# Router products with the tokens as stationary operand, biases added on VectorE, and a new order of work in the token stage

**Trace summary.** The page is one execution under the profiler, slowest core; times in us unless marked ns, Lnnn a source line. Parts: engine busy times, 40 slices in busy tenths (PEclk is TensorE's granted clock), DMA queues, the critical chain, the costliest instruction groups (busy, mean ns, idle before and its releaser), DMA issues. The chain is left out here.

```text
span 2440.9 us, 37565 instructions
## 1 busy us (share of the span) xinstructions
PE 2200.6 (90%) x14710; PEld 1828.5 (75%) x14710; DVE 1470.1 (60%) x3044; ACT 910.6 (37%) x1476; POOL 489.4 (20%) x470
## 2 busy tenths in 40 slices
PE   6999899999995999968989999999599999968999
PEld 3666789888884888846877777788478888747777
DVE  4333467665764676564788888873465555474332
ACT  4222366665652434324444444432322222211221
POOL 0111433333323110010333333310000000053000
PEclk9999899999997999979999999999799999988999
DMA  3110467666655221012566666641311111040000
GB/s 153 44 44 1 159 219 255 227 244 212 251 185 183 84 63 46 2 45 88 208 229 233 247 216 235 226 171 41 121 46 39 32 32 33 17 134 26 18 18 18
DMA packets 79432, 295.53 MB, mean 121 GB/s; under 512 B 14485, under 2 KB 14997, under 8 KB 77978
## 3 DMA queue, kind: packets, MB, share of 16 engines
q0 software_dynamic: 39648, 172.72, 20.0%
q1 hardware_dynamic: 39610, 120.42, 14.7%
HBM read 266.25 MB, written 14.25 MB: 115 GB/s over the span
## 5 line engine op out<-in xcount | busy, mean ns | idle before, releaser
L74 PE MATMUL tok_ps<-tok_xT,tok_w 128*128 128x256 f32 (+1 forms) x770 | 239.2, 311 | 16.0 <-DVE tok_xT L630 11.5
L75 PE MATMUL tok_ps<-tok_xT,tok_w 128*128 128x256 f32 (+1 forms) x770 | 236.4, 307 | 0.0
L76 PE MATMUL tok_ps<-tok_xT,tok_w 128*128 128x256 f32 (+1 forms) x770 | 236.4, 307 | 0.0
L1618 POOL DMA_INDIRECT mem_found<-in_experts,mem_row x128 | 166.7, 1302 | 343.3 <-DVE h L1825 266.8
L74 PE MATMUL mem_gu<-mem_xT,mem_w 128*128 128x512 f32 x512 | 205.9, 402 | 14.9 <-ACT mem_act_out L1679 14.7
L76 PE MATMUL mem_gu<-mem_xT,mem_w 128*128 128x512 f32 x512 | 202.8, 396 | 0.0
L75 PE MATMUL mem_gu<-mem_xT,mem_w 128*128 128x512 f32 x512 | 202.6, 396 | 0.0
L74 PE MATMUL at_mm<-at_xT,at_w 128*128 128x256 f32 x640 | 198.0, 309 | 2.8 <-DVE at_xT L1260 1.4
L622 DVE TENSOR_TENSOR tok_w<-tok_landing,tok_w 128x1792 fp32r<-128x1792 f32 x65 | 131.4, 2025 | 103.5 <-ACT tok_w L538 103.5
L75 PE MATMUL at_mm<-at_xT,at_w 128*128 128x256 f32 x640 | 183.7, 287 | 0.0
L76 PE MATMUL at_mm<-at_xT,at_w 128*128 128x256 f32 x640 | 183.6, 287 | 0.0
(11 more groups left out here) (317 smaller groups left out, 5316.9 us busy)
## 6 DMA issues: line engine op xcount, KB each, us to landing
mem_raw<-in_w_mlp SPq DMA_DIRECT2D x64, 768.0 KB, 4.6
tok_x_in<-in_x SPq DMA_DIRECT2D x16, 640.0 KB, 5.7
at_raw<-in_w_at SPq DMA_DIRECT2D x10, 1024.0 KB, 5.1
ysort<-tok_ybuf SPq DMA_DIRECT2D x38, 256.0 KB, 2.7
at_sized<-in_w_ter SPq DMA_DIRECT2D x12, 704.0 KB, 4.1
ter_raw<-in_w_ter SPq DMA_DIRECT2D x33, 256.0 KB, 3.0
at_raw<-at_qT SPq DMA_DIRECT2D x128, 64.0 KB, 2.0
at_raw<-at_kT SPq DMA_DIRECT2D x64, 64.0 KB, 2.0
```

The lines of the kernel that those rows point to most:

```text
L74: pe.matmul(out, left[0], right[0], start=start, stop=False)
L75: pe.matmul(out, left[0], right[1], start=False, stop=False)
L76: return pe.matmul(out, left[1], right[0], start=False, stop=stop)
L1618: pool.indirect_dma_start(out=found[:, slot, k, :], out_offset=None, in_=a["experts"][:, :], in_offset=bass.IndirectOffsetOnAxis(ap=row[:, ...
```

**Timings so far.**

- median of 3 runs: 2442.14 us (2437.34 to 2443.64)
- profiled execution's own time: 2442.64 us
- its span in the trace: 2440.9 us
- granted TensorE clock, mean: 0.957
- TensorE busy: 2200.6 us (90%)
- VectorE busy: 1470.1 us (60%)
- ScalarE busy: 910.6 us (37%)
- GpSimd busy: 489.4 us (20%)

**Task.**

```python
xs = x[:, :out_len * K, :].reshape(B, out_len, D * K)          # 32 x 64 tokens of 1280
xs = _rmsnorm(xs, norm_w)
flat = xs.reshape(-1, D * K)
shared = jax.nn.gelu(flat @ sw1.T + sb1, approximate=False) @ sw2.T + sb2
logits = flat @ router_w.T                                      # 4 experts
probs = jax.nn.softmax(logits.astype(jnp.float32), axis=-1).astype(flat.dtype)
tw, ti = jax.lax.top_k(probs, TOP_K)                            # TOP_K = 2
tw = tw / (jnp.sum(tw, axis=-1, keepdims=True) + EPS_GATE)
gates = jnp.zeros((T, E), dtype=flat.dtype).at[jnp.arange(T)[:, None], ti].add(tw)
h = jax.nn.gelu(jnp.einsum('td,ehd->teh', flat, w1) + b1, approximate=False)
eo = jnp.einsum('teh,eoh->teo', h, w2) + b2
sparse = jnp.einsum('teo,te->to', eo, gates)
return (shared + sparse).reshape(B, out_len, OUT_DIM)
...
h = h + _L0_attn_ref(...)
h = h + _L0_ffn_ref(...)      # the memory and MLP stage
h = h + _L1_attn_ref(...)
h = h + _L1_ffn_ref(...)
```

**Patch.** The router's operands change places: a tile of 128 tokens is loaded and 8 router columns (high and low together), or 4, are streamed. The logits come out token by row, the high and low sums are added by a VectorE reduction, and the transposes of logits and gates are gone. The weighted biases on TensorE are gone too: the shared bias is spread over the partitions once and added as the shared output is copied out; each tile's expert bias is gathered by GpSimd and added as the tile is copied out. The router and the counts stand inside layer 1 of a block's first two units, the turn events of a tile are spread over more places, and scaling a tile is moved ahead. TensorE no longer waits for its own last product of a tile. In the memory and MLP stage four matmul tiles are declared ahead of the small ones, which gives all tiles there other addresses.

```diff
@@ token stage, order @@
-        EVENT_AT = {1: (0, 1), 2: (2, 3), 3: (4,)}
+        EVENT_AT = {0: (0,), 1: (1, 2), 2: (3, 4)}
+        AFTER_1, AFTER_2 = {1: 1, 2: 3}, {0: 0, 1: 2, 2: 4}
...
@@ GpSimd @@
+                def fetch_b2(j):
+                    if j >= 2:
+                        pool.wait_ge(y_ready, (j - 1) * BW)
+                    pool.indirect_dma_start(
+                        out=tile_b2[:, j % 2, :], out_offset=None, in_=a["b2"],
+                        in_offset=bass.IndirectOffsetOnAxis(ap=b2_at[:, j:j + 1], axis=0),
+                    ).then_inc(b2_loaded[j % 2], 16)
...
                     fetch_w(n)
+                    if m == 0:
+                        fetch_b2(j)
...
@@ ScalarE @@
+                scale_x(1)
                 for n in range(NA, NA + NB):
                     j, m = (n - NA) // HC, n % HC
                     gelu(n)
-                    if m == 0 and j + 1 < NT:
-                        scale_x(j + 1)
+                    if m == HC - 1 and j + 2 < NT:
+                        scale_x(j + 2)
...
@@ VectorE @@
                     dve.wait_ge(turned, E + 1)
-                    dve.tensor_copy(logitT, turn[E % 2][0:EXPERTS, :]).then_inc(turn_free, 1)
-                    dve.wait_ge(turned, E + 2)
-                    lg = turn[(E + 1) % 2][:, 0:BT * EXPERTS].rearrange("p (t e) -> p t e", t=BT)
-                    chain(dve.tensor_reduce(logit_max[:], lg, AX.X, ALU.max))
...
+                    lg = turn[E % 2][:, 0:BT * 2 * EXPERTS].rearrange("p (t i e) -> p t e i", t=BT, i=2)
+                    dve.tensor_reduce(scored[:], lg, AX.X, ALU.add).then_inc(turn_free, 1)
+                    dve.wait_ge(turn_free, E + 1)
+                    chain(dve.tensor_reduce(logit_max[:], scored[:], AX.X, ALU.max))
...
-                        dve.tensor_copy(h[:, b * BT + t, :], ps2[t][:]).then_inc(ps2_free, 1)
+                        dve.tensor_tensor(h[:, b * BT + t, :], ps2[t][:], shared_b2[:], ALU.add).then_inc(ps2_free, 1)
...
-                        dve.tensor_copy(ybuf[:, j % 2, t, :], ps2[j % 2 * BW + t][:]).then_inc(y_ready, 1)
+                        dve.tensor_tensor(ybuf[:, j % 2, t, :], ps2[j % 2 * BW + t][:], tile_b2[:, j % 2, :], ALU.add).then_inc(y_ready, 1)
...
                     gates(b)
                     split_hid(b * HC)
-                    copy_gateT(b)
+                    positions(b)
                     split_hid(b * HC + 1)
-                    positions(b)
...
@@ TensorE @@
-                    for kc in range(PC):
-                        ins = product(pe, turn[e % 2][0:EXPERTS, :], [router_hl[:, i, kc, :] for i in range(2)],
-                                      [tokensA(i, kc) for i in range(2)], kc == 0, kc == PC - 1)
+                    for t in range(BT):
+                        score = turn[e % 2][:, t * 2 * EXPERTS:(t + 1) * 2 * EXPERTS]
+                        cols = slice(t * P, (t + 1) * P)
+                        for kc in range(PC):
+                            pe.matmul(score, tokensA(0, kc)[:, cols], router_hl[:, kc].rearrange("p i e -> p (i e)"),
+                                      start=kc == 0, stop=False)
+                            ins = pe.matmul(score[:, 0:EXPERTS], tokensA(1, kc)[:, cols], router_hl[:, kc, 0, :],
+                                            start=False, stop=kc == PC - 1)
                     ins.then_inc(turned, 1)
...
-                def turn_logits(b):
...
-                def turn_gates(b):
...
-                def biases(b):
...
                     for kc in range(PC):
+                        if n < NA and n % HC == 0:
+                            pe.wait_ge(turn_free, n // HC * TURNS + kc + 1)
+                        if beside and kc == beside[0]:
+                            beside[1](n // HC)
                         ins = product(pe, out, [slot(n, i)[:, kc * P:(kc + 1) * P] for i in range(2)], right[kc],
                                       kc == 0, kc == PC - 1)
...
-                    if m == HC - 1:
-                        pe.wait_ge(l2_done, (n // HC + 1) * BT if n < NA else NBLK * BT + ((n - NA) // HC + 1) * BW)
-                        pe.sem_inc(unit_used, 1)
-                    else:
+                    if m < HC - 1:
                         ins.then_inc(unit_used, 1)
...
-                    route(b)
-                    layer1(n)
-                    turn_logits(b)
-                    layer1(n + 1)
-                    turn_gates(b)
-                    count(b)
-                    layer1_done = n + 2
-                    biases(b)
+                    layer1(n, (3, route))
+                    layer1(n + 1, (4, count))
                     layer2(n)
-                    layer1(layer1_done)
+                    layer1(n + 2)
...
                     layer1(n)
-                    if j + 1 < NT:
-                        for i in EVENT_AT.get(m, ()):
-                            turn_event(j + 1, i)
+                    if j + 1 < NT and m in AFTER_1:
+                        turn_event(j + 1, AFTER_1[m])
                     if n > NA:
                         layer2(n - 1)
+                    if j + 1 < NT and m in AFTER_2:
+                        turn_event(j + 1, AFTER_2[m])
...
@@ memory and MLP stage @@
+        w = s.sb("w", [P, SLOTS, 2, WM], F32R)
+        xT = s.sb("xT", [P, 2, DC, BLK], F32R)
+        hidT = s.sb("hidT", [P, 2, 2, BLK], F32R)
+        wq = s.sb("wq", [P, 2, DC * P], F32R)
         stat = s.sb("stat", [P, BT, 6])
...
```

More of the change, by code:

```diff
@@ L256, in token_stage @@
     NB = NT * HC
-    TURNS = PC + 4
+    TURNS = PC + 2
     EVENTS = PC // 2
@@ L280, in token_stage @@
         router = s.sb("router", [P, PC * EXPERTS])
-        router_hl = s.sb("router_hl", [P, 2, PC, EXPERTS], F32R)
-        b2 = s.sb("b2", [MLPS, D])
-        gateT = s.sb("gateT", [MLPS, BLK])
+        router_hl = s.sb("router_hl", [P, PC, 2, EXPERTS], F32R)
+        shared_b2 = s.sb("shared_b2", [P, D])
+        scored = s.sb("scored", [P, BT, EXPERTS])
         logit_max = s.sb("logit_max", [P, BT])
@@ L291, in token_stage @@
         top_sum = s.sb("top_sum", [P, BT])
-        gate = s.sb("gate", [P, BT, MLPS])
+        gate = s.sb("gate", [P, BT, EXPERTS])
         tri = s.sb("tri", [P, P])
@@ L315, in token_stage @@
         expert = s.sb("expert", [P, NT])
+        b2_at = s.sb("b2_at", [P, NT], U32)
         before = s.sb("before", [P, NT])
@@ L326, in token_stage @@
         tile_no = marks[:, 2 * EXPERTS + BW + HC:]
-        logitT = gateT[0:EXPERTS, :]
+        tile_b2 = square[:, 0:2 * D].rearrange("p (s n) -> p s n", s=2)
         xs = x_in[:].rearrange("p (s t) c -> p s t c", s=2)
@@ L362, in token_stage @@
         gate_ready = s.sem("gate_ready")
-        bias_done = s.sem("bias_done")
+        b2_loaded = [s.sem(f"b2_loaded{i}") for i in range(2)]
         l2_done = s.sem("l2_done")
@@ L400, in event, with wait_unit, unit_before @@
             return NBLK * TURNS + j * EVENTS + i
-        def slot_before(n):
+        def wait_unit(eng, n):
+            if n % HC < HC - 1:
+                eng.wait_ge(unit_used, n // HC * (HC - 1) + n % HC + 1)
+            elif n < NA:
+                eng.wait_ge(l2_done, (n // HC + 1) * BT)
+            else:
+                eng.wait_ge(l2_done, NBLK * BT + ((n - NA) // HC + 1) * BW)
+        def unit_before(n):
             u = n - NA
-            return (NA - HC + SLOT[u] + 1 if SLOT[u] < HC else NA) if u < SLOTS else n - SLOTS + 1
-        EVENT_AT = {1: (0, 1), 2: (2, 3), 3: (4,)}
+            return n - SLOTS if u >= SLOTS else NA - HC + SLOT[u] if SLOT[u] < HC else None
+        EVENT_AT = {0: (0,), 1: (1, 2), 2: (3, 4)}
+        AFTER_1, AFTER_2 = {1: 1, 2: 3}, {0: 0, 1: 2, 2: 4}
         with s.block() as block:
@@ L418, in _ @@
                 load_x(0)
-                for dst, src in ((norm_w, a["norm_w"]), (router, a["router"]), (b2, a["b2"]), (tri, a["tri"]),
+                for dst, src in ((norm_w, a["norm_w"]), (router, a["router"]), (shared_b2, a["b2"][EXPERTS].partition_broadcast(P)), (tri, a["tri"]),
                                  (ids, a["ids"]), (marks, a["marks"])):
@@ L487, in fetch_w @@
                     j, m = (n - NA) // HC, n % HC
-                    if SLOT[(n - NA) % SLOTS] == SLOTS - 1 and n - NA < SLOTS:
+                    if unit_before(n) is None:
                         pool.wait_ge(l1_done, NA)
-                    pool.wait_ge(unit_used, slot_before(n) if SLOT[(n - NA) % SLOTS] < SLOTS - 1 or n - NA >= SLOTS else 1)
+                    else:
+                        wait_unit(pool, unit_before(n))
                     pool.indirect_dma_start(
@@ L494, in fetch_w @@
                     ).then_inc(w_loaded[(n - NA) % SLOTS], 16)
-                pool.wait_ge(table_ready, 2)
+                def fetch_b2(j):
[5 more added lines that the diff above has]
+                    ).then_inc(b2_loaded[j % 2], 16)
+                pool.wait_ge(table_ready, 3)
```

(64 more changed lines are left out.)

**After the run.** New time over old: 0.9883, so faster.

The changed kernel takes 2413.84 us (median of 4 runs, 2411.02 to 2414.05) against 2442.89 us before; the ratio is 0.9883, with a 95% interval of 0.9866 to 0.99. The profiled span is 2412.0 us, 28.9 us shorter.

A forecast was written before the change was run, and what follows sets the result against it. TensorE was taken to bound the stage where the change acts; gains of 16 + 6 + 1 = 23 us off 2442 gave 2419 us, range 2394 to 2440, with faster at 0.77, same 0.13, slower 0.10.

The forecast's parts named there:

- 16 us from the expert stretch: Expert stretch: hiding most of 16.0 us of token-chunk waits and dropping the 4.9 us self-wait gains about 16 us.
- 6 from the shared blocks: Four shared blocks: new router and dropped turns and biases gain 6 us, about a third of the full-clock gain.
- 1 from the later stage: Memory and MLP stage: reordering tiles, priced at zero to a few us gained, enters the sum as 1 us.
- a gain of 20 us at full clock: Shared blocks: 8.4 us saved against a router 3 us longer, about 5 us gained a block, 20 in all.
- a loss should the clock fall: Shared-block router: at half rate 80 loads take some 22 us, losing about 7 us a block, 28 over four.
- 0.146 assumed as the upper bound: New router: one product with its 128x128 load costs at most 0.146 us, from 2677 expert products in 390 us.
- the 8.4 that the forecast had the rest of the change save in a block: Shared block: gate turn and biases about 4.5 us, logit turn about 0.4, most of the wait, some 2 of slow clock.
- the old router's 8.5 us as its full-clock price: Shared block: old router runs about 8.5 us; the new one, 11 us at full clock, is 3 more.
- to fill a wait: Shared block: three steps of layer 1 ahead of the router take out most of its 1.56 us wait.
- The bias cost VectorE nothing: Copy-out: adding the bias on VectorE takes the place of a copy; no time of its own in the sum.

**Why the prediction was right in the sum and wrong in its terms.**

The main cause of the 29 us is the new order of the turn events in the expert stretch, with the earlier scaling of a tile: with those two alone put back the kernel took 2446.73 us, against 2413.84 us for the changed kernel and about 2443 us before. Which of the two carries more was not tried. The forecast of 2419 us (16 us from the expert stretch, 6 from the shared blocks, 1 from the later stage) came close by luck: two of its terms were wrong, in opposite directions.

- **The waits of the expert stretch were predicted to give 16 us; the stretch became 31.8 us shorter.** The mechanism was right, the term was mis-sized. It took the idle time from the list of waits, about 21 us, and less than all of it. A wait of 0.54 us there pushed two starts 0.93 us apart where 0.23 is normal, one of 0.30 us pushed them 0.70 apart, and the product behind a wait was slow as well. Over the first sixteen tiles the middle time from one tile's copy-out to the next fell from 23.43 to 22.05 us. That is 1.38 us a tile, where the usual idle time of a tile was recorded as 0.54 and 0.30. One tile took 29.67 us before: TensorE waited 4.44 us in it, and the granted clock was 0.63 over 5 us behind that wait (600 to 605 us). Dropping the self-wait is in the 31.8 us, some 6 to 7 us by the traces; with it alone put back the kernel took 2418.59 us, not told apart from the changed one.
- **The new router was predicted to gain 6 us over the shared blocks; the first expert tile started 7.2 us later.** (In two other traces with the same shared blocks it started 1.3 us later and 2.0 us earlier than before, so in none were the 6 us gained.) The step that failed is the weighing: the forecast set a gain of 20 us at full clock against a loss should the clock fall, and took a third of the gain. The clock fell in every block of the trace. The full-clock price was even too high, 0.111 us a product against the 0.146 assumed as the upper bound (80 of which make 11.7 us, put as 11). But 3.0 us into the second block's router the clock fell from 2.4 to 1.2 GHz, and the products went 0.21 us apart. The router took 14.1 us in place of 8.5, and wide products ran at half clock for 5.7 us more, which lost some 2.8 us (14 of them 0.43 us apart in place of 0.23). Those 5.6 and 2.8 us make the 8.4 that the forecast had the rest of the change save in a block, by dropping the biases, the turns, the wait and the slow clock behind them: the later blocks stayed 61.5 us long.
- **That the cause is the thin products (those of 8 or 4 columns) standing in one run, and not the products themselves, is shown.** With the same products spread between the steps of layer 1 the clock stayed at 1.00 and the kernel took 2388.43 us; with the four router columns stationary again it took 2383.7 us. The headline of the change thus cost 25 to 30 us that its other parts more than paid for. The forecast also took the old router's 8.5 us as its full-clock price; 3.4 us of them ran at a granted clock of 0.50, and at full clock it took 7.0 us.
- **A loss at the head of the first block was not seen.** Three steps of layer 1 moved ahead of the router to fill a wait. In the first block they need shared weights that are still being split, so TensorE waited 4.42 us that the old router had covered. The last turn of the second block's chunks starts at 98.31 us in place of 92.20, so most of the 7.2 us arise in the first block. With that block's router put first again the kernel took 2407.83 us and this turn came 2.8 us earlier, but the interval of the time touches the changed kernel's, so the size stays open.
- **The tiles of the later stage, priced at zero to a few us, gave 3 to 4.6 us**, with gate and up products of 390 ns in place of 396. With the old places alone put back the stage took 627.2 us again, as before the change, against 622.6 to 624.0; why a place matters stays open.
- **The bias cost VectorE nothing, as predicted.** The copy-out of an expert tile takes 684 ns with the addition, 683 ns as a copy. The gather of the biases was not tried by itself.

The longest wait came from program order too: before the change ScalarE stood 4.72 us at a weight copy for a later unit, and the chunk pair needed next stood behind it. With the pair turned a step earlier, no wait for chunks is left in the changed kernel's trace of the stretch behind its first tile. The hazard itself remains. In two other traces with the new order ScalarE stood 9.50 and 7.82 us at such a copy, and TensorE then waited 6.29 and 4.61 us for a hidden part. The trace of the changed kernel has no such stall, which is some 6 us of the 31.8 (the tile of 29.67 us against 23.43); whether its timing or chance spares it is open.

**What to carry to other kernels.**

Size a wait of TensorE by the distance of the starts around it, not by its recorded idle time, and look for the in-order queue in which the needed work stands behind something that is merely early. Do not gather many thin products with large loads into one run: place them between wide products, or keep the wide operand moving. When work is moved ahead to fill a wait, check what it needs in the first round, where nothing is ready yet. Before taking a stretch's length as its price, look at the granted clock inside it.

**What the runs showed of the hardware.**

- Weight loads did not hold TensorE's clock up. From 100.9 to 115 us loads were in flight without a gap (14.10 of 14.10 us) and the engine never waited, yet the granted clock fell to 0.50, that is 1.2 GHz, 3.0 us after the first thin product, and came back 5.7 us after wide products began again. The Trainium skill, "TensorE: Matmul & The Clock Gate", section "What's actually happening", says that "the default state is throttled, and activity releases the throttle"; the trace agrees that the clock came back under wide products, but an engine that the profile calls 100% busy was throttled all the same, so busy time alone does not tell the clock.
- A product of 4 or 8 columns with a 128x128 load costs 0.111 us from start to start at 2.4 GHz and 0.213 us at 1.2 GHz, with loads in flight all the time, so a load and its product slow down with the clock. The same page of the Trainium skill, section "LDWEIGHTS (loading the stationary operand)", gives the time of a load as its columns divided by 1.2, in ns; for 128 columns that makes an estimate of 107 ns. The trace agrees at the upper level and shows twice that at the lower.
- The fall does not come at the same place in each execution. With the later stage's tiles alone put back, which leaves the token stage as it is in the changed kernel, the second block's router took 12.2 us (99.21 to 111.41), not 14.1, and the first expert tile started at 279.27 us, not 285.08. With the turn events put back, which leaves the shared blocks as they are, the router took 12.1 us (99.35 to 111.49), blocks 58.3 us in place of 61.5, and the first expert tile started at 275.89. The kernel before had it at 277.92, inside this range. So the 7.2 us are one trace's figure, and traces of the same shared blocks, in which the clock fell at other places, differ from it by 6 to 9 us.
- The clock fell in the old kernel's blocks too. It was 0.50 from 95.1 to 98.5 us, where the products of 512 columns with four stationary columns stood 0.42 us apart, and TensorE had stood idle for 0.42, 0.48 and 1.56 us between 90.6 and 94.42.
